# Attention chunks written out without a loop, and score banks split 1 + 3 + 3 instead of 2 + 2 + 2

### What does this kernel compute?

```python
qkv = jnp.einsum('bxyc,cf->bxyf', x, w_qkv)
q, k, v = jnp.split(qkv, 3, axis=-1)          # each (B, 4096, 4 heads, 32)
q = l2norm_axis1(q)
k = l2norm_axis1(k)
sim = jnp.einsum('bihd,bjhd->bhij', q, k) * SCALE      # SCALE = 10
attn = jax.nn.softmax(sim, axis=-1)
out = jnp.einsum('bhij,bjhd->bhid', attn, v)
...
out = jnp.einsum('bxyd,dc->bxyc', out, w_out) + b_out
```

### Which lines change?

Chunks are a Python loop in all engines' programs, so each image's 8 chunks stand one behind the other; only the loop over images is left. Head 0's scores always go to bank 7, those of heads 1 to 3 to banks 0 to 2 or 3 to 5 by turns, and PV stays in bank 6. ScalarE's and VectorE's steps of a tile become 512 and 1536 columns. The values of a tile are multiplied two tiles behind the scores (before: one). The row sums have no bank: they go through bank 7 between the scores of tiles 5 and 6 of the next chunk, and ScalarE copies them to SMC in SBUF. The queries are read from Q itself, without the copies to QS.

```diff
-BUFFERS = 3
-SCORED = STEPS * NCH + 2
+SCORED = STEPS * NCH
+LEAD = 1
+HEADS = (range(LEAD), range(LEAD, H))
+PART = (slice(0, LEAD * CH), slice(LEAD * CH, H * CH))
-def buffer(s):
-    return BUFFERS - 2 if s % STEPS == STEPS - 1 else s % STEPS % BUFFERS
-def freed_by(s):
-    return max(w for w in range(s) if buffer(w) == buffer(s))
+def bank(tile, h):
+    return 7 if h < LEAD else tile % 2 * 3 + h - LEAD
+def freed_by(tile, p):
+    return 2 * tile - 2 if p == 0 else 2 * tile - 3
...
# ScalarE, in exponentials(c); s == 3 && c: copy_out as before
                         act.wait_ge(s_scores, b * SCORED + c * STEPS + (s + 1))
-                        nc.scalar.activation(exps(jt, p), S[buffer(s)].rearrange("p a n -> p (a n)"), ACT.Exp,
+                        nc.scalar.activation(exps(jt, p), scored(c * T + jt, p).rearrange("p a n -> p (a n)"), ACT.Exp,
                                              scale=SCALE0).then_inc(s_exp, 1)
-                with act.Fori(0, NCH // 2) as two:
-                    exponentials(two * 2, two)
-                    exponentials(two * 2 + 1, None)
+                        if c and s == 2 * SUMMED + 3:
+                            act.wait_ge(s_sum, b * NCH + c)
+                            nc.scalar.activation(SMC[:, :], SM, ACT.Copy).then_inc(s_smc, 1)
+                for c in range(NCH):
+                    exponentials(c)
...
# VectorE
-                            before(lambda: reciprocals(chunk))
+                            before(lambda: reciprocals(chunk, s_smc, SMC[:, :]))
-                    with dve.Fori(0, NCH // 2) as two:
-                        attend(two, 0, True)
-                        attend(two, 1, True)
+                    for c in range(NCH):
+                        attend(c, True)
...
# TensorE
+                def scores(tile, p, safe):
+                    c, jt = tile // T, tile % T
+                    for h in HEADS[p]:
+                        rows = slice(D * h, D * h + D)
+                        last = mm(BK[bank(tile, h)], K[rows, jt * P:(jt + 1) * P], Q[rows, c * CH:(c + 1) * CH], stop=safe)
...
+                    pe.wait_ge(s_v, b * NCH + NCH)
+                    for tile in range(NCH * T):
+                        c, jt = tile // T, tile % T
...
+                        for p in range(2):
+                            if freed_by(tile, p) >= 0:
+                                pe.wait_ge(s_exp, b * (STEPS * NCH) + (freed_by(tile, p) + 1))
+                            if c and jt == SUMMED + 2 and p == 0:
+                                pe.wait_ge(s_smc, b * NCH + c)
+                            scores(tile, p, safe)
+                        if tile > 1:
+                            valued(tile - 2)
+                        if c and jt == SUMMED + 1:
+                            pe.wait_ge(s_exp, b * (STEPS * NCH) + (2 * tile + 1))
+                            sums(b * NCH + c, (c + 1) % 2)
+                    valued(NCH * T - 2)
+                    valued(NCH * T - 1)
```

More of the change, by code:

```diff
@@ L134, in hybrid_kernel @@
         KE = sb("KE", [P, 2 * N])
-        EA = sb("EA", [P, 2, 2, 2 * CH])
+        EA = sb("EA", [P, 2, H * CH])
         RM = sb("RM", [P, H, CH])
-        QS = sb("QS", [P, 2, CH])
         XN = sb("XN", [P, T, C])
         Z = sb("Z", [P, N])
-        E = KE[:, :].rearrange("p (r s n) -> p r s n", r=RING, s=2)
+        E = KE[:, :].rearrange("p (r n) -> p r n", r=RING)
         SQ = KE[:, :].rearrange("p (m n) -> p m n", m=2)
         KT, QE = KE[:, 0:N], KE[:, N:2 * N]
-        QT = EA[:, :, :, :].rearrange("p k s n -> p (k s n)")
-        ACC = XT[:, :].rearrange("p (g s n) -> p g s n", g=2, s=2)
-        DACC = RM[:, :, :].rearrange("p (s i) n -> p s (i n)", s=2)
+        QT = EA[:, :, :].rearrange("p k n -> p (k n)")
+        ACC = XT[:, :].rearrange("p (g n) -> p g n", g=2)
+        DACC = RM[:, :, :].rearrange("p h n -> p (h n)")
         ZX = RM[:, :, :].rearrange("p (k t) n -> p k t n", k=2)
@@ L184, in hybrid_kernel @@
         REC = sb("REC", [P, CH])
+        SMC = sb("SMC", [P, CH])
         Z2 = sb("Z2", [P, 2, 2 * C])
@@ L206, in hybrid_kernel @@
         BK = [BK8[:, i, :] for i in range(8)]
-        S = [BK8[:, 2 * i:2 * i + 2, :] for i in range(BUFFERS)]
-        PV, SM = BK[2 * BUFFERS], BK[2 * BUFFERS + 1]
-        GS = S[buffer(STEPS)]
+        PV, SM = BK[6], BK[7]
         s_settled = sem("s_settled")
@@ L234, in hybrid_kernel @@
         s_bias = sem("s_bias")
-        s_q_in = sem("s_q_in")
         s_scores = sem("s_scores")
@@ L245, in hybrid_kernel @@
         s_sum = sem("s_sum")
+        s_smc = sem("s_smc")
         s_pvc = sem("s_pvc")
@@ L303, in exps, with head_exps, scored @@
         def exps(jt, p):
-            return EA[:, jt // 4 % 2, p, :] if aside(jt) else E[:, slot(jt), p, :]
+            return EA[:, jt // 4 % 2, PART[p]] if aside(jt) else E[:, slot(jt), PART[p]]
+        def head_exps(jt, h):
+            columns = slice(h * CH, (h + 1) * CH)
+            return EA[:, jt // 4 % 2, columns] if aside(jt) else E[:, slot(jt), columns]
+        def scored(tile, p):
+            first = bank(tile, HEADS[p][0])
+            return BK8[:, first:first + len(HEADS[p]), :]
         k_order = (*range(HCH, NCH), *range(HCH))
@@ L331, in load_x @@
                     sp.dma_start(XN[:, :, :].rearrange("p t c -> p (t c)")[:, part], x_v[b, :, part]).then_inc(s_x_in[i], 16)
[L333 to L351, removed]
             def store(b):
@@ L361, in _ @@
             with sp.Fori(0, batches - 1) as b:
-                queries(b)
                 sp.wait_ge(s_bias, b * 4 + 4)
@@ L367, in _ @@
                 store(b)
-            queries(batches - 1)
             store(batches - 1)
@@ L395, in _, with normalise @@
                                             BO0[:, :].unsqueeze(1).to_broadcast([P, T // 4, C]), ALU.add).then_inc(s_bias, 1)
-                def normalise(after, place):
+                def normalise(c):
+                    after = b * NCH + c + 1
                     pool.wait_ge(s_rec, after + 1)
                     pool.wait_ge(s_pvc, after + 1)
-                    nc.gpsimd.tensor_tensor(Q[:, bass.ts(place, CH)], PVC[:, :], REC[:, :], ALU.mult).then_inc(s_ot, 1)
+                    nc.gpsimd.tensor_tensor(Q[:, c * CH:(c + 1) * CH], PVC[:, :], REC[:, :], ALU.mult).then_inc(s_ot, 1)
                 def maxima(c):
@@ L421, in accumulate @@
                             settle(pool)
-                        nc.gpsimd.dma_start(DACC[:, p, :], EA[:, k % 2, p, :], accum_op=ALU.add).then_inc(s_dacc[p], 16)
+                        nc.gpsimd.dma_start(DACC[:, PART[p]], EA[:, k % 2, PART[p]], accum_op=ALU.add).then_inc(s_dacc[p], 16)
                     freed(c, k)
@@ L441, in _ @@
                     maxima(0)
-                    with pool.Fori(0, NCH) as c:
+                    for c in range(NCH):
                         for k in range(1, ASIDE):
-                            if k == 4:
-                                with pool.If(c):
-                                    normalise(b * NCH + c, c)
+                            if k == 4 and c:
+                                normalise(c - 1)
                             added(c, k)
-                        maxima(c + 1)
+                        if c + 1 < NCH:
+                            maxima(c + 1)
+                    pool.sem_inc(s_gred, 1)
                 with pool.Else():
                     pool.sem_inc(s_gred, NCH + 1)
-                    with pool.Fori(0, NCH) as c:
+                    for c in range(NCH):
                         for k in range(1, ASIDE):
-                            if k == 4:
-                                with pool.If(c):
-                                    normalise(b * NCH + c, c)
+                            if k == 4 and c:
+                                normalise(c - 1)
                             accumulate(c, k)
-                normalise(b * NCH + NCH, 0)
+                normalise(NCH - 1)
                 for i, c in enumerate(q_order):
@@ L519, in copy_out, with exponentials @@
                     nc.scalar.activation(PVC[:, :], PV, ACT.Copy).then_inc(s_pvc, 1)
-                def exponentials(c, first):
+                def exponentials(c):
                     for s in range(STEPS):
                         jt, p = s // 2, s % 2
-                        if s == 3 and first is None:
+                        if s == 3 and c:
                             copy_out(b * NCH + c)
-                        elif s == 3:
-                            with act.If(first):
-                                copy_out(b * NCH + c)
                         if p == 0:
@@ L730, in _ @@
                 first, others = slice(0, CH), slice(CH, N)
-                v.tensor_scalar(QS[:, 0, :], Q[:, first], SMALL[:, 9:10], None, ALU.mult).then_inc(s_qs, 1)
+                v.tensor_scalar(Q[:, first], Q[:, first], SMALL[:, 9:10], None, ALU.mult).then_inc(s_qs, 1)
                 dve.wait_ge(s_gm, b * 3 + 3)
```

(114 more changed lines are left out.)

1 line of the change is left out of this document (removed).

### What does the profiler show before the change?

One profiled execution on the slowest core, in us unless ns is written; L12 is line 12 of the kernel. 1 busy time (PEld: TensorE's weight loads), 2 busy tenths in 40 slices (PEclk: granted clock), 3 DMA queues, 4 the chain that ended last, 5 costly groups with the idle time before them and its releaser, 6 DMA issues.

```text
span 3285.1 us, 62787 instructions
## 1 busy us (share of the span) xinstructions
PE 3053.2 (93%) x20400; PEld 1135.5 (35%) x20400; DVE 2550.4 (78%) x3652; ACT 2425.9 (74%) x3168; POOL 688.8 (21%) x726
## 2 busy tenths in 40 slices
PE   6999999979899999998989999999888999999988
PEld 3222222375422222237532222223743222222374
DVE  5878787878687878787868787778786878778877
ACT  5888888744688888874468888887446888888644
POOL 1112121114211111111421111111152212111115
PEclk8999999988899999998989999999898999999989
DMA  2555556400155555540015565554002555545400
GB/s 64 111 103 106 107 108 131 91 1 20 38 107 101 113 101 114 118 91 1 20 43 110 98 115 100 116 109 90 1 20 50 109 104 107 109 95 99 83 1 26
DMA packets 76197, 265.31 MB, mean 81 GB/s; under 512 B 8608, under 2 KB 10688, under 8 KB 75840
## 3 DMA queue, kind: packets, MB, share of 16 engines
q0 software_dynamic: 64512, 234.91, 37.9%
q1 hardware_dynamic: 11328, 25.85, 2.1%
HBM read 10.12 MB, written 8.39 MB: 6 GB/s over the span
## 4 chain that ended last, share of the span: by engine, by line
PE 81%; issue 10%; DVE 5%; DMA 1%; POOL 1%; ACT 0%; SPq 0%; DVEq 0%; POOLq 0%; ACTq 0%
PE BK L1043 80%; DVE X L1016 2%; PE BK L1048 1%; DMA RM<-EA 1%; POOL KE L463 1%; DVE ST L688 0%; DVE ST L649 0%; DVE X L1008 0%; SPq L322 0%; DVE RU L643 0%; DVE RU L642 0%; DMA XN<-in_x 0%; DVE X L853 0%; POOL Q L403 0%; ACT XT L559 0%
## 5 line engine op out<-in xcount | busy, mean ns | idle before, releaser
L823 DVE TENSOR_TENSOR XT<-XT,KE 128x1024 f32<-128x1024 f32 x1344 | 1547.3, 1218 | 257.8 <-ACT KE L540 257.6
L540 ACT ACTIVATE KE<-BK 128x1024 f32<-128x1024 f32 x1536 | 1491.4, 1022 | 282.8 <-PE BK L1043 194.0
L1043 PE MATMUL BK<-QS,K 32*128 32x512 f32 x8224 | 1325.0, 651 | 59.0 <-issue 59.0
L1043 PE MATMUL BK<-KE,V 128*32 128x512 f32 x6144 | 829.5, 613 | 0.0
L1043 PEld LDWEIGHTS BK<-QS,K 32*128 32x128 f32 x8224 | 429.9, 185 | 960.4 <-issue 514.0
L422 POOL DMA_DIRECT2D RM<-EA x448 | 391.7, 925 | 1705.4 <-ACT EA L540 1499.2
L540 ACT ACTIVATE EA<-BK 128x1024 f32<-128x1024 f32 x512 | 499.7, 1021 | 56.8 <-PE BK L1043 31.1
L1043 PEld LDWEIGHTS BK<-KE,V 128*32 128x32 f32 x6144 | 122.0, 108 | 595.8 <-ACT KE L540 352.7
L1043 PE MATMUL BK<-EA,V 128*32 128x512 f32 x2048 | 272.7, 605 | 0.0
L797 DVE TENSOR_TENSOR XT<-KE 128x1024 f32<-128x1024 f32 x64 | 75.5, 1222 | 253.1 <-ACT KE L540 253.1
L1043 PE MATMUL BK<-WEXP,XT 128*128 128x512 f32 x512 | 236.0, 607 | 15.3 <-DVE X L1016 15.3
(11 more groups left out here) (153 smaller groups left out, 1850.0 us busy)
## 6 DMA issues: line engine op xcount, KB each, us to landing
RM<-EA POOLq DMA_DIRECT2D x448, 512.0 KB, 6.1
XN<-in_x SPq DMA_DIRECT2D x16, 512.0 KB, 6.4
out<-X SPq DMA_DIRECT2D x16, 512.0 KB, 2.6
QS<-Q SPq DMA_DIRECT2D x28, 256.0 KB, 4.3
WEXP<-in_L_ffn_expert_w SPq DMA_DIRECT2D x1, 512.0 KB, 6.5
CONST<-in_consts SPq DMA_DIRECT2D x1, 384.0 KB, 6.1
WQKV<-in_L_conv_w_qkv SPq DMA_DIRECT2D x1, 192.0 KB, 2.4
WQKV<-in_L_attn_W_qkv SPq DMA_DIRECT2D x1, 192.0 KB, 6.3
```

What stands on the lines that cost most here:

```text
L540: nc.scalar.activation(exps(jt, p), S[buffer(s)].rearrange("p a n -> p (a n)"), ACT.Exp, scale=SCALE0).then_inc(s_exp, 1)
L823: v.tensor_tensor(acc, acc, exps(jt, p), ALU.add).then_inc(s_adds, 1)
L1043: return nc.tensor.matmul(o, lhsT, rhs, start=start, stop=stop, skip_group_check=shared)
```

### How fast was the old version?

| | us |
|---|---|
| median of 3 runs | 3294.57 (3291.92 to 3295.43) |
| profiled execution, its time | 3286.95 |
| its span | 3285.1 |
| PE busy (matmuls) | 3053.2 (93%) |
| VectorE (DVE) busy | 2550.4 (78%) |
| ScalarE (ACT) busy | 2425.9 (74%) |
| GpSimd (POOL) busy | 688.8 (21%) |
| PE, score matmuls | 1325.0, x8224 |
| ACT, exponentials of 128x1024 | 1491.4 + 499.7, mean 1022 and 1021 ns |
| DVE, additions of 128x1024 (line 823) | 1547.3, mean 1218 ns |

### What happened to the run time?

New time over old: 0.9593, so faster.

The changed kernel takes 3162.94 us (median of 4 runs, 3157.53 to 3164.09) against 3295.0 for the kernel before (4 runs): ratio 0.9593, 95% interval 0.9575 to 0.9612, so 132 us less. The profiled execution has a span of 3161.8 us; that of before, 3285.1, lay some 8 us under its kernel's median, so the two traces differ by 123.3.

What follows compares the result with a forecast made beforehand. The prediction took the attention to be bound by TensorE: 3294.6 - 113 (loop and rotation) - 82 (steady state) + 56 (sums through bank 7) = 3156 us. It predicted 3155 us, range 3095 to 3235.

Steps and rivals of the forecast that it cites:

- The loop turns: At the chunk loop's turns on TensorE: 7.6 us each, 12 times, 91 us; without the last step's 1.1, 6.5 and 78.
- The misplaced last step of a chunk: At each chunk end, a step sharing a buffer with the wrong step: 1.1 us back by unbroken rotation, 35 us at 32 ends.
- The steady state: Attention tiles between chunk ends: scores near the values' 1.00 us, 2.07 us a tile, 0.08 less, times 1024: 82 us gained.
- The strongest way to the other side: Head 0's single bank makes a closed chain, 2.35 us a tile instead of 2.15: 205 us lost, 3440 us; slower given 0.06.
- The sums through bank 7: Row sums sharing bank 7 delay the next scores: some 2 us a chunk more than before, 28 times, 56 us lost.
- loop and rotation: First gain, at loop turns and other chunk ends: 91 and 22 us, 113 us in all, on TensorE's path.

### Why the prediction came out right, and where its terms were off

**The main cause.** The kernel became 132 us faster (3295 to 3163 us). About half of that comes from writing the chunks (512 queries each) out as straight code, a quarter from score buffers that go round without a break, and a quarter from the new shape of the banks. With the loop over chunks written out alone the kernel took 3227.3 us, 68.6 less than before; with the three score buffers of two banks also going round without a break at the end of a chunk, 3195.5, another 31.8 less. Only the last 32.5 us are the banks split 1 + 3 + 3 with all that belongs to them: the row sums through bank 7, the queries read from Q, and the unequal DMAs. The parts of that last step but for the sums were not run one by one.

**The loop turns** were predicted to cost 6.5 us each, 78 us at 12 turns. The mechanism is right and the size a little too large: 68.6 measured. At a turn the trace of the kernel before shows 3.70 us in which TensorE is idle and waits for nothing that the profile shows, and behind it 6.1 us at a granted clock of 0.50, the lower of the two levels (1.2 of 2.4 GHz), with 1.00 before the stop and from 0.99 to 1.00 behind that stretch. With the chunks written out both are gone at that place. The Trainium skill, "Advanced Engine Details and Errata", section "Control Flow Timing", gives about 51 ns for an unconditional branch and 108 ns for a conditional one. No run here times a branch by itself, but one or two of them would not make up the 3.70 us. What the engine does in that time was not tested.

**The misplaced last step of a chunk** was predicted at 1.1 us for each of 32 chunk ends, 35 us. 31.8 measured. The step shared the buffer of the step two before it instead of three, and so its scores waited a whole exponential longer.

**The steady state** was predicted at 2.07 us a tile (128 keys), down from 2.15, by scores nearly as short as the 1.00 us of the values and some waiting on ScalarE. Measured 2.07, by another sum: scores of all four heads come to 1.07 us from start to start, 1.07 + 1.00 makes the tile, and TensorE does not wait in it. ScalarE, at 2.07 a tile as well, has no gap that the profile names either, and the runs do not tell which of the two would bind first. The Trainium skill, "TensorE: Matmul & The Clock Gate", section "Part 3: Packing small matmuls — row/col tiling", says that matmuls on different row groups of the array run at the same time. The trace agrees: eight entries of about 645 ns each lie within 1.14 us. The reason given, that all four heads can be issued at once, was only half of it. With a single wait ahead of all four heads but exponentials still of 1024 columns, the scores were just as short, yet the tile grew to 2.25 us and the kernel from 3195.5 to 3286.9, because ScalarE stood idle 0.31 us in each tile until the next scores were there. So the short exponential behind the wait, and the long one that covers the way to the next scores, are needed as well.

The strongest way to the other side that the prediction named was a closed chain of exponential, wait, scores and exponential on head 0's single bank, at 2.35 us a tile. A chain of that kind exists: with one wait and equal pieces it made the 2.25 us, 1.02 of them the exponential and 1.23 the way from its end to the start of the next. With head 0's exponential of 0.60 us the same way would give 1.83 (an estimate from these numbers), which is below 2.07, and the changed kernel's tile of 2.07 shows that it does not bind there.

**The sums through bank 7** are the mis-sized term: predicted as some 2 us a chunk more than before, 56 us. The changed kernel without these sums took 3109.3 us, 53.6 less, so all that the sums cost is 1.9 us a chunk. But 0.86 of that was there before, when they had a bank of their own (1.86 us from values to scores with them, 1.00 without). The change added about 1.05 a chunk, 29 us. The prediction's 2 us are thus the whole price and not the difference; among its parts it named the next scores' own 1 us, which is work of the rhythm in any case, and the end of the 1536-column exponential, which cost less than 0.1 us there (the sums ran to 210.02, the exponentials to 210.06, and the copy began at 210.08).

**What it left out.** Two costs. Ahead of a chunk's fourth tile TensorE now loses 0.63 us behind ScalarE's copy of PV, where it was 0.36 with two-bank buffers: some 8 us over 28 chunks, worked out from single places in the traces. And the stages around the attention, which the diff hardly touches, take 24 us more in the changed kernel's trace (896 against 872 us for four images; the profiled execution of the kernel before was some 8 us quicker than its median). Most of it goes with the split of the banks: these stages took 870 to 883 us in all four kernels with buffers of two banks, and 896 and 897 in the two with the 1 + 3 + 3 banks, with the sums and without. One part is seen: DMAs that add up every fourth tile land 6 us behind the end of an image's attention, and the merge that waits for them starts 6.1 us behind it, where it started 2.7 us behind it in the kernel before and in both kernels with two-bank buffers written out (first image). The rest goes with a lower granted clock in the stretch ahead of the experts (0.59 against 0.65 in the second image); no run isolates it.

Errors of opposite sign stood side by side: 29 us instead of 56 for the sums, 100 instead of 113 for loop and rotation, about 92 instead of 82 for the tiles (0.09 times 1024, an estimate), and some 20 to 30 not thought of for the copy of PV and the stages (an estimate too). So 3156 was near 3163 in part by luck.

One sentence ahead of the prediction is wrong: it says that values followed the scores by one tile before. In the kernel before, too, the scores of tile jt + 1 are followed by the values of tile jt - 1. The distance is two in both, and no part of the gain comes from it.

### What carries over to other kernels?

Look at the seams first: a loop turn on the engine that sets the time, and any step that breaks a rotation of buffers, are found in a timeline in a minute, and here they held three times what the repartition of banks brought net. When two engines hand buffers to each other, try unequal pieces, the short one where the other engine waits for it and the long one to cover the way back; here equal pieces left gaps on both. And a shared bank costs the round trip over the second engine, once per use: price it against the same work in its own bank, not against nothing.

### What did the runs show of the hardware?

A loop turn of two chunks of straight code left TensorE idle for 3.70 us and ScalarE for 4.44 us, and then TensorE ran 6.1 us at a granted clock of 0.50; with the chunks as straight code, TensorE's waits inside an image's attention of 256 tiles were at most 0.8 us. A stretch whose TensorE is hardly idle can thus lose well more to a short stop than the stop itself: of the 6.5 us that a turn cost in the trace, 3.7 were idle time, and the 68.6 us that came back are 5.7 a turn.
